# A graph-attention block on eight cores: V's bias moved into rank rows, the second norm's scale and shift moved behind its transposes, each norm following its own residual

### What is the reference?

```python
hs = layer_norm(x, ln1_scale, ln1_bias)             # 4096 x 512
ht = layer_norm(h_target, ln1_scale, ln1_bias)
q = (ht @ Wq + bq).reshape(T, 8, 64) / 8
k = (hs @ Wk + bk).reshape(S, 8, 64)
v = (hs @ Wv + bv).reshape(S, 8, 64)
logits = where(adj != 0, einsum('thd,shd->hts', q, k), -1e30)
ctx = einsum('hts,shd->thd', softmax(logits), v).reshape(T, 512)
ht = layer_norm(ht + ctx @ Wo + bo, ln2_scale, ln2_bias)
ff = gelu(ht @ W1) @ W2                             # 512 -> 2048 -> 512
out = _layernorm(x + ht + ff)                       # no scale, no shift
```

### What does the change do?

V's bias no longer enters in the context: its row is placed beside K's in one tile (partitions 0 and 32), and `rank_sums` multiplies it into the rank rows of V with a matmul of one row, as it did for K. The context's four biased copies and four biased subtractions per tile of targets become one plain copy and one subtraction. In the second norm, tiles 0 to 2 are normalised by one VectorE instruction, (h - mean) * rstd, transposed, and scaled and shifted by ScalarE after the transpose, where scale and shift are one number per partition (four instructions into a float32 tile, then the copy that is the high part). Their row form for the last residual is scaled and shifted later, inside the feed-forward. Tile 3 keeps the old way. VectorE, TensorE, ScalarE and GpSimd take the work of the end stage in a new order.

```diff
-    bk_row = mem["rows"][0:1, 4]
+    b_rows = [mem["rows"][at:at + 1, 4] for at in (0, 32)]
     ones_row = mem["rows"][0:1, 3, 0:P]
-    bk_at = edge[0:1, 1].rearrange("p j t -> p (j t)").bitcast(F32)[:, 0:P]
-    bk, bq, bv, scale_col, bias_col = (mem["cols"][:, i] for i in range(5))
+    b_at = edge[0:64, 1].rearrange("p j t -> p (j t)").bitcast(F32)[:, 0:P]
+    bq, scale_col, bias_col, scale2_col, bias2_col = (mem["cols"][:, i] for i in (1, 3, 4, 5, 6))
...
+    def h32(q):
+        return sums[:, 1, q % 2].rearrange("p (k s) -> p k s", k=KT)
...
-        sp.dma_start(bk_row, io["bk_row"]).then_inc(cols_in, 16)
+        for i in range(2):
+            sp.dma_start(b_rows[i], io["b_rows"][i:i + 1]).then_inc(cols_in, 16)
...
-            if f == 1:
-                for q in range(QT):
+            if f < 2:
+                for q in ((0, 1, 2), (3,))[f]:
...
-            if task[0] in ("TQ", "H"):
+            if task[0] == "TQ":
                 q = task[-1]
-                to = tq[0] if task[0] == "TQ" else h2t[0]
-                act.copy(to[:, :, q * P:(q + 1) * P], result.rearrange("p (k s) -> p k s", k=KT)).then_inc(act_took, 1)
+                act.copy(tq[0][:, :, q * P:(q + 1) * P], result.rearrange("p (k s) -> p k s", k=KT)).then_inc(act_took, 1)
+            elif task == ("H", QT - 1):
+                act.copy(h2t[0][:, :, T - P:T], result.rearrange("p (k s) -> p k s", k=KT)).then_inc(act_took, 1)
+            elif task[0] == "H":
+                q = task[-1]
+                if q > 1:
+                    wait_taken(act, ("H", q - 2))
+                for k in range(KT):
+                    act.activation(h32(q)[:, k], result[:, k * P:(k + 1) * P], ACT.Identity,
+                                   scale=scale2_col[:, k:k + 1], bias=bias2_col[:, k:k + 1]).then_inc(ctx_h32_ok, 1)
+                act.wait_ge(ctx_h32_ok, QT + KT * (q + 1))
+                act.copy(h2t[0][:, :, q * P:(q + 1) * P], h32(q)).then_inc(act_took, 1)
...
-            cols = slice(q * P, (q + 1) * P)
-            for m in range(PAIRS):
-                act.activation(ctx[0][:, m, cols], sums[:, 0, q % 2, m * P:(m + 1) * P], ACT.Identity,
-                               bias=bv[:, m:m + 1]).then_inc(ctx_ok, 1)
+            act.copy(ctx[0][:, :, q * P:(q + 1) * P], sums[:, 0, q % 2].rearrange("p (m t) -> p m t", m=PAIRS)).then_inc(ctx_h32_ok, 1)
...
+        take(("H", 0))
+        take(("H", 1))
         split(1)
-        for q in range(QT):
-            take(("H", q))
+        take(("H", 2))
         split(2)
+        take(("H", QT - 1))
...
-                dve.tensor_tensor(lo[:, :, cols], result.rearrange("p (k s) -> p k s", k=KT), hi[:, :, cols].bitcast(F32),
+                full = result.rearrange("p (k s) -> p k s", k=KT) if task[0] == "TQ" or q == QT - 1 else h32(q)
+                dve.tensor_tensor(lo[:, :, cols], full, hi[:, :, cols].bitcast(F32),
...
-                dve.wait_ge(ctx_ok, PAIRS * q + m + 1)
-                dve.scalar_tensor_tensor(ctx[1][:, m, cols], sums[:, 0, q % 2, m * P:(m + 1) * P], bv[:, m:m + 1],
-                                         ctx[0][:, m, cols].bitcast(F32), ALU.add, ALU.subtract).then_inc(ctx_lo_ok, 1)
+            dve.wait_ge(ctx_h32_ok, q + 1)
+            dve.tensor_tensor(ctx[1][:, :, cols], sums[:, 0, q % 2].rearrange("p (m t) -> p m t", m=PAIRS),
+                              ctx[0][:, :, cols].bitcast(F32), ALU.subtract).then_inc(ctx_lo_ok, 1)
...
-        inverse_den(0)
-        inverse_den(1)
-        context(0)
-        context(1)
-        context_lo(0)
-        context_lo(1)
-        inverse_den(2)
-        inverse_den(3)
-        context(2)
-        context(3)
-        context_lo(2)
-        context_lo(3)
...
+        def normalise(q):
+            dve.wait_ge(rstd_ok, QT + q + 1)
+            dve.tensor_scalar(ht[:, q], ht[:, q], mv[:, 1, q, 0:1], rstd[:, q:q + 1],
+                              ALU.subtract, ALU.mult).then_inc(z_ok, 1)
+
+        inverse_den(0)
+        inverse_den(1)
+        context(0)
+        inverse_den(2)
+        context_lo(0)
+        context(1)
+        inverse_den(3)
+        context_lo(1)
+        context(2)
         residual(0)
+        context_lo(2)
+        context(3)
+        normalise(0)
+        context_lo(3)
         residual(1)
-        for q in range(2):
-            less_mean(1, q, scale2)
-        for q in range(2):
-            times_rstd(1, q, bias2)
+        normalise(1)
+        take(("H", 0))
         residual(2)
-        take(("H", 0))
         take(("H", 1))
+        normalise(2)
         residual(3)
-        for q in range(2, QT):
-            less_mean(1, q, scale2)
-        for q in range(2, QT):
-            times_rstd(1, q, bias2)
+        less_mean(1, QT - 1, scale2)
+        times_rstd(1, QT - 1, bias2)
         take(("H", 2))
         take(("H", 3))
...
+                if q < QT - 1:
+                    dve.tensor_tensor(ht[:, q], ht[:, q], scale2, ALU.mult).then_inc(end_rows_ok, 1)
+                    dve.tensor_tensor(x_own[:, q], x_own[:, q], bias2, ALU.add).then_inc(end_rows_ok, 1)
+                    dve.wait_ge(end_rows_ok, QT + 3 * q + 2)
...
-                                     start=(k == 0 and n == 0), stop=(k == KT - 1 and n == 2 and i == 1))
-            if i == 0:
-                last = pe.matmul(rank_ps[i][at], bk_at[:, 0:HD], bk_row, start=False, stop=True)
+                                     start=(k == 0 and n == 0), stop=False)
+            row = slice(32 * i, 32 * i + 1)
+            last = pe.matmul(rank_ps[i][at], b_at[row, 0:HD], b_rows[i], start=False, stop=True)
             last.then_inc(rank_sum_ok, 1)
...
-            pe.wait_ge(ctx_lo_ok, PAIRS * q + m + 1)
+            pe.wait_ge(ctx_lo_ok, q + 1)
...
-        spread_inverse(0)
-        spread_inverse(1)
+        for q in range(3):
+            spread_inverse(q)
         for q in range(QT):
             for m in range(PAIRS):
                 attention_out(m, q)
             if q == 0:
-                spread_inverse(2)
                 spread_inverse(3)
+            else:
+                if q < 3:
+                    turn(("H", q - 1))
...
         for half in range(2):
-            turn(("H", 2 * half))
-            turn(("H", 2 * half + 1))
+            if half == 1:
+                turn(("H", 3))
             wait_taken(pe, ("H", 2 * half + 1))
             for f in range(2):
                 up(f, slice(half * T // 2, (half + 1) * T // 2))
+                if (half, f) == (0, 0):
+                    turn(("H", 2))
...
-    shared["bk_row"] = a["bk"].reshape(1, D)
+    shared["cols"] = np.stack([a[n].reshape(KT, P).T for n in ("bk", "bq", "bv", "ln1_scale", "ln1_bias", "ln2_scale", "ln2_bias")], axis=1)
+    shared["b_rows"] = np.stack([a["bk"], a["bv"]])
```

More of the change, by code:

```diff
@@ L360, in sync @@
             sp.dma_start(ht[:, q], ht_rows[q]).then_inc(ht_in, 16)
-        sp.dma_start(mem["cols"][:], io["cols"]).then_inc(cols_in, 16)
+        sp.dma_start(mem["cols"][:], io["cols"][:, 0:5]).then_inc(cols_in, 16)
         load_w(1)
@@ L1224, in fast_regions @@
     sb("ones", [P, HD])
-    sb("cols", [P, 5, KT])
+    sb("cols", [P, 7, KT])
     sb("nm_i", [P, ST + QT], I32)
@@ L1349, in fast @@
     top_row_ok, top_ok, top_turned, top_all, shift_ok = (sem(n) for n in ("top_row_ok", "top_ok", "top_turned", "top_all", "shift_ok"))
-    den_ok, rden_ok, spread_ok, ctx_raw_ok, ctx_ok, ctx_lo_ok, attn_ok, h1_ok = (sem(n) for n in (
-        "den_ok", "rden_ok", "spread_ok", "ctx_raw_ok", "ctx_ok", "ctx_lo_ok", "attn_ok", "h1_ok"))
+    den_ok, rden_ok, spread_ok, ctx_raw_ok, ctx_h32_ok, ctx_lo_ok, attn_ok, h1_ok = (sem(n) for n in (
+        "den_ok", "rden_ok", "spread_ok", "ctx_raw_ok", "ctx_h32_ok", "ctx_lo_ok", "attn_ok", "h1_ok"))
     f_hi_ok, f_lo_ok, up_ok, gelu_ok, g_lo_ok, down_ok = (sem(n) for n in (
@@ L1629, in gpsimd @@
         pool.memset(rank_cols, 0.0).then_inc(ident_ok, 1)
-        pool.memset(bk_at, 0.0).then_inc(ident_ok, 1)
+        pool.memset(b_at, 0.0).then_inc(ident_ok, 1)
         pool.wait_ge(ident_ok, 7)
-        pool.memset(bk_at[:, 2:4], 1.0).then_inc(rank_cols_ok, 1)
-        pool.memset(bk_at[:, 34:36], 1.0).then_inc(rank_cols_ok, 1)
+        pool.memset(b_at[:, 2:4], 1.0).then_inc(rank_cols_ok, 1)
+        pool.memset(b_at[:, 34:36], 1.0).then_inc(rank_cols_ok, 1)
         def inverse_std(n, q):
@@ L1939, in times_rstd @@
             dve.wait_ge(rstd_ok, i)
-            dve.wait_ge(z_norm, i)
+            dve.wait_ge(z_norm, i if n == 0 else QT + 1)
             dve.scalar_tensor_tensor(ht[:, q], ht[:, q], rstd[:, q:q + 1], bias, ALU.mult, ALU.add).then_inc(z_ok, 1)
@@ L2072, in context @@
             if q > 1:
-                dve.wait_ge(ctx_ok, PAIRS * (q - 1))
-                dve.wait_ge(ctx_lo_ok, PAIRS * (q - 1))
+                dve.wait_ge(ctx_h32_ok, q - 1)
+                dve.wait_ge(ctx_lo_ok, q - 1)
```

(8 more changed lines are left out.)

### Where does the old version spend its time?

The page is one execution under the profiler, slowest core; times in us unless marked ns, Lnnn a source line. Parts: engine busy times, 40 slices in busy tenths (PEclk is TensorE's granted clock), DMA queues, the critical chain, the costliest instruction groups (busy, mean ns, idle before and its releaser), DMA issues.

```text
span 577.8 us, 9274 instructions; the slowest of 8 cores (575.8 to 577.8 us)
## 1 busy us (share of the span) xinstructions
PE 544.4 (94%) x3511; PEld 358.2 (62%) x3511; DVE 460.2 (80%) x560; ACT 314.4 (54%) x393; POOL 71.5 (12%) x61
## 2 busy tenths in 40 slices
PE   4798989999999999999999999999999897999995
PEld 1566646666666655666665566666543377888883
DVE  5876788689999988998998899889959896544436
ACT  1475445666655665665665566566569733243340
POOL 2430001001001000100100010000000123343432
PEclk9999999999999999999999999999999998999999
DMA  8943163332133231231323111310044208000002
GB/s 218 289 124 101 2 157 84 51 99 93 4 92 88 43 92 39 92 56 40 97 33 92 40 37 3 110 37 2 2 151 141 72 3 291 2 1 0 2 2 77
DMA packets 35791, 42.70 MB, mean 74 GB/s; under 512 B 17347, under 2 KB 17347, under 8 KB 35738
## 3 DMA queue, kind: packets, MB, share of 16 engines
q1 hardware_dynamic: 35738, 42.01, 26.8%
HBM read 40.72 MB, written 1.11 MB: 72 GB/s over the span
## 4 chain that ended last, share of the span: by engine, by line
PE 76%; DVE 16%; issue 5%; ACT 2%; DMA 0%; POOLq 0%; SPq 0%; POOL 0%; DVEq 0%; ACTq 0%
PE f_w_ps L2322 26%; PE f_acc_ps L2415 15%; PE f_s_ps L2403 12%; PE f_acc_ps L2531 8%; DVE f_sums L2057 4%; PE f_acc_ps L2541 4%; PE f_w_ps L2311 3%; PE f_s_ps L2541 3%; DVE f_prob_late L2038 2%; DVE f_prob L2038 2%; PE f_w_ps L2302 1%; PE f_acc_ps L2370 1%; DVE f_stats L1924 1%; ACT f_prob L1864 1%; DVE f_x_stats L1954 1%
## 5 line engine op out<-in xcount | busy, mean ns | idle before, releaser
L2322 PE MATMUL f_w_ps<-f_wkv,f_zt 64*128 64x512 f32 x768 | 190.3, 391 | 0.0
L2322 PE MATMUL f_w_ps<-f_zt,f_wkv 64*128 64x512 f32 x720 | 184.3, 391 | 2.3
L2322 PEld LDWEIGHTS f_w_ps<-f_zt,f_wkv 64*128 64x128 f32 x720 | 130.5, 184 | 26.2 <-PE f_w_ps L2322 12.3
L2322 PEld LDWEIGHTS f_w_ps<-f_wkv,f_zt 64*128 64x128 f32 x768 | 134.8, 184 | 15.1
L2403 PE MATMUL f_s_ps<-f_q,f_kst 64*128 64x512 f32 x726 | 107.9, 401 | 4.5 <-ACT f_prob_late L1864 1.9
L1864 ACT ACTIVATE f_prob_late<-f_s_ps,f_top,f_x_scale 128x1024 f32<-128x1024 f32 x60 | 72.4, 1207 | 70.4 <-PE f_s_ps L2403 51.8
L1864 ACT ACTIVATE f_prob<-f_s_ps,f_top,f_x_scale 128x1024 f32<-128x1024 f32 x61 | 73.7, 1207 | 67.6 <-PE f_s_ps L2403 58.2
L2403 PEld LDWEIGHTS f_s_ps<-f_q,f_kst 64*128 64x128 f32 x726 | 65.2, 184 | 48.3 <-issue 23.9
L2038 DVE TENSOR_TENSOR f_prob<-f_prob,f_edge 128x1024 f32<-128x1024 f32 x60 | 73.1, 1218 | 20.0 <-ACT f_prob L1864 19.8
L2038 DVE TENSOR_TENSOR f_prob_late<-f_prob_late,f_edge 128x1024 f32<-128x1024 f32 x60 | 73.3, 1221 | 13.1 <-ACT f_prob_late L1864 13.0
L2057 DVE TENSOR_TENSOR f_sums<-f_sums,f_prob 128x1024 f32<-128x1024 f32 x60 | 73.4, 1223 | 2.6 <-ACT f_prob L1864 0.7
(11 more groups left out here) (145 smaller groups left out, 576.4 us busy)
## 6 DMA issues: line engine op xcount, KB each, us to landing
f_xt<-in_xt SPq DMA_DIRECT2D x32, 256.0 KB, 4.6
f_adj<-in_adj_t SPq DMA_DIRECT2D x16, 512.0 KB, 4.6
f_w_raw<-in_w SPq DMA_DIRECT2D x4, 2048.0 KB, 13.7
f_z<-in_x SPq DMA_DIRECT2D x28, 256.0 KB, 2.8
f_ht<-in_h_target SPq DMA_DIRECT2D x4, 256.0 KB, 5.3
f_sums<-in_Wq SPq DMA_DIRECT2D x2, 512.0 KB, 7.9
f_v<-in_x SPq DMA_DIRECT2D x1, 1024.0 KB, 11.3
f_sums<-in_Wk SPq DMA_DIRECT2D x2, 512.0 KB, 13.7
```

What stands on the lines that cost most here:

```text
L2322: last = pe.matmul(task_bank(task), x, y, start=((part, k, i) == (0, 0, 0)), stop=False)
```

### What were the times without the change?

| quantity | value |
|---|---|
| time, median of 3 runs | 580.71 us (579.35 to 580.74) |
| profiled execution | 579.65 us, span 577.8 us (slowest core) |
| spans of the eight cores | 575.8 to 577.8 us |
| TensorE matmul busy | 544.4 us, 94% of the span |
| VectorE busy | 460.2 us, 80% |
| ScalarE busy | 314.4 us, 54% |
| GpSimd busy | 71.5 us, 12% |

### Faster or slower?

Change in run time: -0.24%.

| | before | after |
|---|---|---|
| time, median of 10 runs | 580.09 us (579.09 to 580.74) | 578.64 us (578.49 to 578.98) |
| profiled execution | 579.65 us | 578.70 us |
| its span, slowest core | 577.8 us | 576.8 us |

The ratio is 0.9976, 95% interval 0.9968 to 0.9985: faster by 1.4 us.

A forecast was written before the change was run, and what follows sets the result against it. TensorE was taken as the bound engine where the change acts. From 580.7 us, 2.3 us gained at the end (1.6 plus 0.7 for the clock) and 1.1 us added at the start gave 579.5 us, range 577.6 to 581.6.

The forecast's parts named there:

- The end stage makes the gain: Between denominators and feed-forward, TensorE's 2.27 us wait before `up` all but vanishes; 1.6 us net, 2.3 us with the clock.
- a later first projection: End stage: a third spread and a third reciprocal come before the first output projection, making it some 0.7 us later.
- The clock's share in the end stage: First half of `up`: up to 0.9 us gained if TensorE's clock stays up without the gap; 0.7 us counted.
- One more matmul of one row: At the start, after `rank_sums` on a busy TensorE: V's bias costs one more one-row matmul, 1.07 us, charged in full.
- The context's smaller pieces: Context's high and low parts: eight small instructions a pair (2.45 us on ScalarE) become two, but were mostly hidden.
- The second half's wait: Ahead of the second half of `up`: TensorE's 1.56 us wait for VectorE's low part stays as it is.
- What scale and shift behind the transposes do: Second norm: ScalarE pays about 1.2 us more per tile, hidden for tiles 0 and 1; later scaling fills VectorE's idle time.

The follow-up runs named there:

- the order alone: The kernel after, but V's bias is added in the context again, in four copies and four subtractions per tile; median 577.61 us, ratio 0.9963.

### Why was the prediction right, and where its steps missed?

The forecast was 579.5 us from 580.7 us, a gain of 1.2 us; measured were 578.64 us against 580.09 us, a gain of 1.4 us.

- **The end stage makes the gain: held, a little larger than forecast.** The claim was that TensorE's wait of 2.27 us ahead of the first half of `up` goes, since tiles 0 and 1 are transposed while the projections of tiles 2 and 3 run, less 0.7 us for a later first projection, plus 0.7 us from a clock that stays up: 2.3 us. Measured from the second denominators to the second half of `up`: 29.15 us before, 26.55 us after, 2.60 us less. The wait became 0.22 us. The first projection starts 5.91 us after the denominators, where it started 5.16 us after them before: 0.75 us later, as charged. But that price came back: the spread moved ahead of the first projection no longer stands behind it (1.97 us of spreads between the first two projections became 1.09 us), so the first half of `up` starts 2.05 us earlier, 20.01 us after the denominators against 22.06 us, and not 1.6 us. The other 0.55 us are gained from there to the second half.
- **The clock's share in the end stage: held in size, but given back.** In the profiled execution of the kernel before, five cores ran the first half of `up` at low clock and needed 29.1 us for the stage; the three others needed 28.45 us with the same 2.27 us wait. That is the 0.7 us, reached in part by luck: the bound of 0.9 us came from nine matmuls in 1.34 us, while core 4 ran all 24 at full clock in 3.14 us (below), 1.31 us less than the slowest core's 4.45 us, and 0.7 us of that reached the second half. But those three had lost the clock near 55 us instead, and after the change all eight cores lose it there, for 0.84 us on the slowest (from the first scores to the denominators, 412.26 us before and 413.10 us after; core 4 before, with low clock there, took 413.09 us). The prediction did not look for a second place where the clock falls; in these two executions the term came to nothing.

```profile
478.91 3.14 PE L2531 MATMUL f_acc_ps<-f_hg,f_w 128*128 128x256 f32 x24 [2.27 <-DVE f_hg L2011]
```

- **One more matmul of one row, charged in full at 1.07 us: held.** The first scores come 1.00 us later, and with that matmul left out (and V's bias with it) the kernel took 576.9 to 577.2 us.
- **The context's smaller pieces, called mostly hidden: mis-sized.** With everything but the bias's move, so with four copies and four subtractions per tile, the end stage took 27.34 us instead of 26.55 us: worth 0.79 us, since they hold up tile 1's norm on VectorE. It still does not pay for the matmul. That kernel took 577.61 us (ratio 0.9963, interval 0.9948 to 0.9977), about 1 us less than the whole change; the two intervals overlap, so the size of that is not firm. Its shorter start and longer end stage make 0.2 us (1.00 less 0.79); its slowest core also kept its clock in the middle (412.31 us).
- **The second half's wait, left at 1.56 us: held** (1.45 us); a wait of 0.56 us for GpSimd's weights ahead of the second matmul group of `up` was not foreseen.
- **What scale and shift behind the transposes do: missed.** The prediction counted the move only as a cost, 1.2 us of ScalarE per tile, which measured 1.50 us, and put the whole gain down to the order in which the tiles go. What it buys was not seen: with the norms in the new order but scale and shift still added as rows on VectorE, the kernel took 585.47 to 587.32 us, 1.2% more than before. Two instructions that read a tile and a row from memory stood beside a subtraction of GpSimd and took 2.68 and 2.82 us in place of 0.75 us; with GpSimd made to wait, the same work took 580.25 and 580.55 us (ratio 1.0009, interval 0.9989 to 1.0029), no faster than before. So the order without the move gained nothing in either run, though the second also pays for GpSimd's later weights (TensorE waits 1.68 us for them in place of 0.56 us). The change's one instruction per tile, which reads one tile and two columns, takes 0.54 us; with the two row instructions the first half of `up` starts 1.0 us later (21.01 us after the denominators), even where GpSimd does not hold them.

So the main cause of the measured gain is the end stage, 2.60 us shorter on the slowest core: the transposes run between the projections and the wait of 2.27 us is down to 0.22 us, so that the first half of `up` starts 2.05 us earlier, and from there 0.55 us are won where TensorE keeps its clock. From that go 1.00 us for the bias's matmul and 0.84 us for low clock in the middle, which leaves 0.76 us. Over all eight cores of the two profiled executions the means say the same: the end stage went from 28.87 to 26.57 us, the way to the first scores from 10.22 to 11.13 us, the middle from 412.59 to 413.13 us, 0.85 us in all. The median of all listed core spans went from 577.0 us (eleven executions) to 576.2 us (ten), 0.8 us.

The medians, 1.4 us apart, are those of the slowest core, and the rest goes with its clock. Of the eleven executions of the kernel before with a list of cores, the four of 580.05 us and more have a slowest core whose mean granted clock is 0.990 or 0.991; in the seven up to 579.98 us it is 0.993 to 0.995, and after the change 0.995 or 0.996 in all ten. These longer executions were not traced, so it is not shown where those cores lost their clock, nor that the change is what stops it. That the forecast of 1.2 us lies so close to 1.4 us is therefore partly luck: 0.3 us more in the end stage, 0.84 us of low clock that was not in the sum, and a gain on the slowest core that was not in it either. Nor is it shown that the change causes the early loss of clock: in the one execution profiled of each kernel it met three of eight cores before, eight after, six with the order alone and seven with the bias's move alone.

The Trainium skill ("SBUF — State Buffer", Who interferes with whom) says that VectorE and GpSimd share one pair of ports under an exclusive lock, so that a VectorE instruction with two inputs in SBUF and a GpSimd instruction that reads it wait for one another, while one with at most one such input, outside VectorE's two-port modes, does not. The traces agree, with 2.68 and 2.82 us against 0.75 us for the first case. For the second, the kernel after has a residual with one input in PSUM (0.68 us) and the norm's statistics (0.70 us) run inside a GpSimd subtraction from 478.55 to 480.95 us, as long as elsewhere. The change's own norm of tile 2 met that subtraction for 0.16 us only (478.17 to 478.71 us), so what saved it may be its time as well as its operands:

```profile
478.55 2.40 POOL L1670 TENSOR_TENSOR f_w<-f_w_raw,f_w 128x1024 fp32r<-128x1024 f32 x1 [0.97 <-ACT f_w L1903]
478.63 0.68 DVE L2189 TENSOR_TENSOR f_ht<-f_s_ps,f_ht 128x512 f32<-128x512 f32 x1
479.35 0.70 DVE L1937 BATCH_NORM_STATS2 f_stats<-f_ht 128x6 f32<-128x512 f32 x1
```

### What carries over to other kernels?

When a norm is split so that its tiles can follow one another, count for every VectorE instruction how many full tensors it reads, and look at what GpSimd does at that moment: one operand fewer, or another moment, can be worth more than the instruction's own length (here 2 us per collision, and the clock behind it). Per-column factors can be moved behind a transpose, where they are one number per partition and a copy to another engine is due anyway. Work that a new order moves ahead of a step costs only what is not saved behind it (here 0.75 us ahead of the first projection, 0.88 us behind it). Split a change with two halves before keeping it whole: here the bias's half costs 1.00 us at the start and wins 0.79 us at the end.

### What did the runs show of the hardware that was not expected?

- Whether a wait costs TensorE its clock is not told by the wait alone. In one execution of the kernel before, cores 4 and 7 had the same 2.27 us wait ahead of `up`; core 4 came out of it at full clock, core 7 lost it. Core 4 had lost it near the start, where core 7 had not:

```profile
55.00:56.50 1.50, 1.50 (x10) 1.22 (x8) 1.47 (x3) 1.19 (x2) 0.00 (x0) 0.50 0.04 11
...
478.90:482.00 3.10, 3.09 (x24) 2.93 (x24) 3.00 (x7) 0.00 (x0) 0.99 (x1) 1.00 0.98 263
```

  These are windows of core 4 of the kernel before; core 7's of the same stretches, below, stand at 1.00 and 0.71.

```profile
55.00:56.50 1.50, 1.50 (x16) 1.22 (x14) 1.47 (x2) 0.96 (x1) 0.00 (x0) 1.00 0.14 44
...
478.80:482.00 3.20, 3.17 (x19) 3.17 (x20) 3.10 (x7) 0.00 (x0) 0.99 (x1) 0.71 0.95 334
```

  The Trainium skill ("TensorE: Matmul & The Clock Gate", Part 1) says that the monitor behind the clock runs freely and is not started by the kernel; that one wait ended in two ways on two cores is in keeping with it. Nor must the clock fall in one place or the other: with the new order and the bias left in the context, two of eight cores ran both stretches at full clock. The time is that of the slowest of eight cores, so a clock won back in one place counts only where it is not lost in another: here 0.7 us were won in the end stage and 0.84 us lost near the start.
- A VectorE instruction held by GpSimd shows as a longer instruction (2.68 us), not as idle time before it; the same line's length elsewhere (0.75 us) gives it away.
